# Expert feed-forward with the down products three steps behind the up products in place of two

### What does this kernel compute?

```python
x = x + layernorm(attention_over_channels(layernorm(x)))     # 16 heads of 16 channels
# then the feed-forward part, 7 routed experts with 2 chosen per token, and a shared one:
h = layernorm(x) * ...                                       # 8192 x 256
logits = h @ Wr;  top_vals, top_idx = top_k(logits, 2);  gates = softmax(top_vals)
xe = ...                                                     # tokens sent to 7 experts, 732 slots each
a = xe @ W1;  b = xe @ W3                                    # "up": 256 -> 1024, per expert
ye = (silu(a) * b) @ W2                                      # "down": 1024 -> 256
shared = (silu(h @ W1s) * (h @ W3s)) @ W2s                   # the same shape, for all tokens
x = x + layernorm(routed + shared)
```

### What was edited?

The down product of step m-3, in place of m-2, follows the up products of step m; the products that are left over at a chunk's end go behind the first three up products of the next chunk (all three behind the first one, where a held chunk follows an expert's); `act` has three buffers; the results of the chunk before are taken from the banks at step 3 in place of 2, and stored two places later. To make room in SBUF, the all-ones tile, the row of zeros and the small tiles of the closing normalization go: the identity is built in place, the zeros are written into a dead part of `wqk` by GpSimd at place 170 of the last batch, and the small tiles lie in `place_of`.

```diff
-        ones = sb("ones", [P, P])
-        zrow = sb("zrow", [P, D])
+        zrow = wqk[:, 0, :]
...
-        act = sb("act", [P, 2, GW])
+        act = sb("act", [P, 3, GW])
...
-        t_mv = [sb(f"t_mv{k}", [P, GT, 2]) for k in range(SLOTS)]
-        t_ve = [sb(f"t_ve{k}", [P, GT])[:, :] for k in range(SLOTS)]
...
+        late = lambda k, n: once(place_of)[:, k * 5 * GT + n * GT:k * 5 * GT + (n + 1) * GT]
+        t_mv = [once(place_of)[:, k * 5 * GT:k * 5 * GT + 2 * GT].rearrange("p (t w) -> p t w", w=2) for k in range(SLOTS)]
+        t_ve, t_scale, t_bias = ([late(k, n) for k in range(SLOTS)] for n in (2, 3, 4))
...
+        BEHIND = 3
+        def act_freed(c, m):
+            return OPEN + c.n * FM + (m - 1 if m < 2 else -2 if m == 2 else m - 2)
...
-        put(B - 1, 0, 0, [("indices", 200)])
+        put(B - 1, 0, 0, [("indices", 200), ("zero_row", 170)])
...
-                    if place == 6 and n > 0:
+                    if place == 2 * BEHIND + 2 and n > 0:
                         store_y(*divmod(n - 1, GB))
...
+            sp.wait_ge(zero_ok, 1)
             for j in range(NZERO):
-                sp.dma_start(y_zero[j], zrow[:, :]).then_inc(spare_out, 16)
+                sp.dma_start(y_zero[j], zrow).then_inc(spare_out, 16)
...
+            def zero_row(b, q):
+                pool.wait_ge(m_pe, b * MP + 4)
+                v.memset(zrow, 0.0).then_inc(zero_ok, 1)
...
 # ScalarE: high
-                s.activation(act_hi[:, m % 4, 0:c.w], act[:, m % 2, 0:c.w], ACT.Copy).then_inc(ahi_ok, 1)
+                s.activation(act_hi[:, m % 4, 0:c.w], act[:, m % 3, 0:c.w], ACT.Copy).then_inc(ahi_ok, 1)
 # ScalarE: body
-                    if m == (1 if hurried(prev, c) else 2) and prev is not None:
+                    if m == (1 if hurried(prev, c) else BEHIND) and prev is not None:
                         take_y(prev)
                     act_e.wait_ge(a_ps, c.n * FM + (m + 1))
-                    act_e.wait_ge(alo_ok, OPEN + c.n * FM + (m - 1))
+                    act_e.wait_ge(alo_ok, act_freed(c, m))
                     a = bank[4 if c.wide and m % 2 else 0]
-                    s.activation(act[:, m % 2, 0:c.w], a[:, 0:c.w], ACT.Silu).then_inc(silu_ok, 1)
+                    s.activation(act[:, m % 3, 0:c.w], a[:, 0:c.w], ACT.Silu).then_inc(silu_ok, 1)
...
 # TensorE: body
-                    if m >= 2:
-                        down(c, m - 2)
+                    if m >= BEHIND:
+                        down(c, m - BEHIND)
                     elif hurried(prev, c):
                         if m == 0:
-                            down(prev, FM - 2)
-                            down(prev, FM - 1)
+                            for late in range(FM - BEHIND, FM):
+                                down(prev, late)
                     elif prev is not None:
-                        down(prev, m + FM - 2)
+                        down(prev, m + FM - BEHIND)
...
 # TensorE: down_last
-                    for m in (FM - 2, FM - 1):
+                    for m in range(FM - BEHIND, FM):
```

More of the change, by code:

```diff
@@ L169, in sandwich_kernel @@
         stage_later = [flat4(xin[:, 0, :, :]), flat4(xin[:, 1, :, :]), flat4(xn[:, :, :])]
-        turned_at = lambda b, q: ((hfull[:, :, :], act[:, :, :])[q] if b == 0 and q < 2 else
+        turned_at = lambda b, q: ((hfull[:, :, :], act[:, 0:KC, :])[q] if b == 0 and q < 2 else
                                   xin[:, q % 2, :, :].rearrange("p t d -> p (t d)").rearrange("p (k n) -> p k n", k=KC))
@@ L190, in sandwich_kernel @@
         outidx = sb("outidx", [P, NG], U32)
-        t_mv = [sb(f"t_mv{k}", [P, GT, 2]) for k in range(SLOTS)]
-        t_ve = [sb(f"t_ve{k}", [P, GT])[:, :] for k in range(SLOTS)]
-        t_scale = [sb(f"t_scale{k}", [P, GT])[:, :] for k in range(SLOTS)]
-        t_bias = [sb(f"t_bias{k}", [P, GT])[:, :] for k in range(SLOTS)]
         stB = sb("stB", [P, GT, 6])
@@ L335, in sandwich_kernel @@
         y_out = [sem(f"y_out{i}") for i in range(2)]
-        spare_z = sem("spare_z")
+        zero_ok = sem("zero_ok")
         spare_out = sem("spare_out")
@@ L349, in sandwich_kernel @@
         t_out = [sem(f"t_out{i}") for i in range(TY)]
-        NCONST = 24
+        NCONST = 23
+        BEHIND = 3
+        def act_freed(c, m):
+            return OPEN + c.n * FM + (m - 1 if m < 2 else -2 if m == 2 else m - 2)
         H_LOADS = 16 * (GB - 1)
@@ L735, in _ @@
             made(v.memset(mhalf[:, :], -0.5))
-            made(v.memset(ones[:, :], 1.0))
+            made(v.memset(ident[:, :], 1.0))
             made(v.memset(onesb[:, :], 1.0))
-            made(v.memset(zrow[:, :], 0.0))
             made(v.memset(headmask[:, :, :], 1.0))
@@ L757, in _ @@
                         allow_small_or_imprecise_dtypes=True))
-            made(v.affine_select(out=ident[:, :], in_=ones[:, :], compare_op=ALU.is_equal, fill=0.0, base=0,
+            made(v.affine_select(out=ident[:, :], in_=ident[:, :], compare_op=ALU.is_equal, fill=0.0, base=0,
                                  pattern=[[-1, P]], channel_multiplier=1))
@@ L796, in u_send @@
                 return step
-            steps = {"x_stats": x_rstd, "o_stats": o_rstd, "u_stats": u_rstd,
+            def zero_row(b, q):
+                pool.wait_ge(m_pe, b * MP + 4)
+                v.memset(zrow, 0.0).then_inc(zero_ok, 1)
+            steps = {"x_stats": x_rstd, "o_stats": o_rstd, "u_stats": u_rstd, "zero_row": zero_row,
                      "u_send0": u_send(0), "u_send1": u_send(1), "u_send2": u_send(2), "u_send3": u_send(3)}
@@ L1077, in silu_ready @@
                 act_e.wait_ge(const_ok, NCONST)
-                s.activation(nothing[:, :], ones[:, 0:1], ACT.Silu)
+                s.activation(nothing[:, :], mhalf[:, 0:1], ACT.Silu)
             steps["h_first"] = h_first
@@ L1701, in low @@
                 dve.wait_ge(dn_done, OPEN + c.n * FM + (m - 3))
-                v.tensor_tensor(act_lo[:, m % 4, 0:c.w], act[:, m % 2, 0:c.w],
+                v.tensor_tensor(act_lo[:, m % 4, 0:c.w], act[:, m % 3, 0:c.w],
                                 act_hi[:, m % 4, 0:c.w].bitcast(F32), ALU.subtract).then_inc(alo_ok, 1)
@@ L1725, in body @@
                     dve.wait_ge(b_ps, OPEN + c.n * FM + (m + 1))
-                    v.tensor_tensor(act[:, m % 2, 0:c.w], bank[(4 if c.wide and m % 2 else 0) + 1][:, 0:c.w],
-                                    act[:, m % 2, 0:c.w], ALU.mult).then_inc(act_ok, 1)
+                    v.tensor_tensor(act[:, m % 3, 0:c.w], bank[(4 if c.wide and m % 2 else 0) + 1][:, 0:c.w],
+                                    act[:, m % 3, 0:c.w], ALU.mult).then_inc(act_ok, 1)
                     ending = nxt is None and m == FM - 1
```

### Where does the old version spend its time?

One profiled execution on the slowest core, in us unless ns is written; L12 is line 12 of the kernel. 1 busy time (PEld: TensorE's weight loads), 2 busy tenths in 40 slices (PEclk: granted clock), 3 DMA queues, 4 the chain that ended last, 5 costly groups with the idle time before them and its releaser, 6 DMA issues.

```text
span 1126.2 us, 19510 instructions
## 1 busy us (share of the span) xinstructions
PE 1059.0 (94%) x6863; PEld 961.8 (85%) x6863; DVE 656.7 (58%) x1714; ACT 504.6 (45%) x895; POOL 387.6 (34%) x347
## 2 busy tenths in 40 slices
PE   7998999999969999989997899999999999999994
PEld 6887888887858888878875789999999999999874
DVE  7668763787643578643775333546364554646586
ACT  3343453443424344433453233535455454535485
POOL 3112651115710114630116521335344433311376
PEclk9999999999989999989999989999999999999998
DMA  8222551144610234540134214425152533315699
GB/s 277 102 95 76 157 180 58 56 150 126 222 46 1 76 116 138 178 169 38 57 131 151 76 46 139 121 51 149 30 140 47 127 84 85 83 24 153 215 235 180
DMA packets 47229, 129.15 MB, mean 115 GB/s; under 512 B 10276, under 2 KB 17576, under 8 KB 47152
## 3 DMA queue, kind: packets, MB, share of 16 engines
q1 hardware_dynamic: 28656, 92.83, 24.6%
q0 software_dynamic: 18496, 35.35, 13.6%
HBM read 73.72 MB, written 54.40 MB: 114 GB/s over the span
## 4 chain that ended last, share of the span: by engine, by line
PE 78%; DVE 9%; issue 5%; POOL 3%; another core or an unknown queue 3%; ACT 1%; DMA 1%; DVEq 0%; SPq 0%; POOLq 0%; ACTq 0%
PE bank L1128 24%; PE bank L1130 23%; PE bank L1129 23%; PE bank L1147 3%; POOL out_dram L898 2%; POOL sb_t_scale L903 1%; DVE sb_act_lo L1702 1%; DVE sb_act L1726 1%; PE bank L1254 1%; PE bank L1307 1%; PE bank L1177 1%; PE bank L1207 1%; PE bank L1266 1%; DVE sb_wup_lo L1458 1%
## 5 line engine op out<-in xcount | busy, mean ns | idle before, releaser
L1726 DVE TENSOR_TENSOR sb_act<-bank,sb_act 128x512 f32<-128x512 f32 (+2 forms) x240 | 148.7, 619 | 380.4 <-PE bank L1130 302.4
L1128 PE MATMUL bank<-sb_h_hi,sb_wup_lo 128*128 128x512 f32 (+2 forms) x960 | 355.7, 371 | 3.7 <-issue 2.5
L1129 PE MATMUL bank<-sb_h_lo,sb_wup_hi 128*128 128x512 f32 (+2 forms) x960 | 350.6, 365 | 1.7 <-issue 1.7
L1130 PE MATMUL bank<-sb_h_hi,sb_wup_hi 128*128 128x512 f32 (+2 forms) x960 | 350.9, 366 | 1.2 <-issue 1.2
L1053 ACT ACTIVATE sb_act<-bank 128x512 f32<-128x512 f32 (+2 forms) x240 | 129.7, 541 | 434.3 <-PE bank L1130 321.9
L1128 PE MATMUL bank<-sb_wdn_hi,sb_act_lo 128*128 128x256 f32 (+1 forms) x848 | 248.1, 293 | 17.4 <-DVE sb_act_lo L1702 13.4
L1129 PE MATMUL bank<-sb_wdn_lo,sb_act_hi 128*128 128x256 f32 (+1 forms) x848 | 240.5, 284 | 0.4 <-issue 0.4
L1130 PE MATMUL bank<-sb_wdn_hi,sb_act_hi 128*128 128x256 f32 (+1 forms) x848 | 240.6, 284 | 0.0
L1130 PEld LDWEIGHTS bank<-sb_h_hi,sb_wup_hi 128*128 128x128 f32 x960 | 181.1, 189 | 25.6 <-issue 2.9
L1128 PEld LDWEIGHTS bank<-sb_h_hi,sb_wup_lo 128*128 128x128 f32 x960 | 181.7, 189 | 23.1 <-issue 4.3
L1129 PEld LDWEIGHTS bank<-sb_h_lo,sb_wup_hi 128*128 128x128 f32 x960 | 181.7, 189 | 20.4 <-issue 3.3
(11 more groups left out here) (265 smaller groups left out, 1243.2 us busy)
## 6 DMA issues: line engine op xcount, KB each, us to landing
sb_xin<-in_L_ffn_W_dram SPq DMA_DIRECT2D x28, 512.0 KB
sb_x<-in_L_attn_x_dram SPq DMA_DIRECT2D x16, 512.0 KB
out_dram<-sb_x SPq DMA_DIRECT2D x16, 512.0 KB, 3.7
sb_xin<-in_L_attn_x_dram SPq DMA_DIRECT2D x14, 512.0 KB, 4.5
sb_xin<-in_x_turned_dram SPq DMA_DIRECT2D x14, 512.0 KB, 4.1
y_scratch<-sb_ysb SPq DMA_DIRECT2D x14, 512.0 KB
sb_xn<-in_L_ffn_W_dram SPq DMA_DIRECT2D x14, 512.0 KB
hT_scratch<-sb_hr SPq DMA_DIRECT2D x12, 512.0 KB
```

Of the source, the lines that this page charges most:

```text
L1128: t_.matmul(o, a_lo, b_hi, start=start, stop=False, skip_group_check=True)
L1129: t_.matmul(o, a_hi, b_lo, start=False, stop=False, skip_group_check=True)
L1130: return t_.matmul(o, a_hi, b_hi, start=False, stop=stop, skip_group_check=True)
L1726: v.tensor_tensor(act[:, m % 2, 0:c.w], bank[(4 if c.wide and m % 2 else 0) + 1][:, 0:c.w], act[:, m % 2, 0:c.w], ALU.mult).then_inc(act_o ...
```

### What were the times without the change?

| | |
|---|---|
| time, median of 3 (lowest to highest) | 1091.64 us (1090.05 to 1092.12) |
| span of the profiled execution | 1126.2 us |
| TensorE matmul busy | 1059.0 us (94%) |
| TensorE weight loads busy | 961.8 us (85%) |
| VectorE busy | 656.7 us (58%) |
| ScalarE busy | 504.6 us (45%) |
| GpSimd busy | 387.6 us (34%) |
| DMA | 129.15 MB, mean 115 GB/s |
| share of TensorE in the chain that ended last | 78% |

### What was expected?

Until about 1040 us TensorE was taken as the bound, and from 1070 us GpSimd's chain. Gains and losses of 5.2 + 0.5 - 1.4 - 1.0 = 3.3 us took 1091.6 to 1088.3 us, range 1083.0 to 1092.5.

### What happened to the run time?

The edit hardly moved the run time (-0.15%).

| | before | after |
|---|---|---|
| time, median of 15 runs (lowest to highest) | 1091.64 us (1089.41 to 1093.33) | 1089.91 us (1088.26 to 1091.51) |
| ratio after to before, 95% interval | | 0.9985 (0.9978 to 0.9991) |
| span of the profiled execution | 1126.2 us | 1087.4 us |
| TensorE matmul busy | 1059.0 us | 1047.9 us |

The change is worth 1.7 us, 0.15%. The spans don't show that size: the profiled execution of before had VectorE stand still several times for nothing in the program, so a second profile of the same kernel was taken. It is the one to compare with, and stands first in the experiments.

A forecast was written before the change was run, and what follows sets the result against it.

The forecast's parts named there:

- The low part's waits vanish: At TensorE's down products: 13.4 us in 14 waits for the activation's low part should nearly go with one more step.
- They are worth 5.2 us, of it 2 us for the one of 4.5 us: Gain from low-part waits: 1.2 us early, 2 us short ones from 560 us on, 2 us the 4.5 us one.
- halving its worth: The long wait's gain discounted by half, 1.0 us off, because the profiled execution is longer than the timed ones.
- The early waits, counted as 1.2 us of gain: Low-part waits before 560 us, 3.1 us in all, were counted as 1.2 us of gain.
- the forecast's own rule for a long wait: Next up product still waits for VectorE's multiply; a long wait shrinks about 0.7 us in narrow chunks, 2 us in wide.
- The third buffer lets Silu start sooner, 0.5 us: In crowded places, the third `act` buffer lets Silu start before the old low part is done: perhaps 0.5 us gained.
- The first chunk loses 1.4 us: First chunk's third up product has no down product behind it; Silu and multiply stand open, 1.4 us lost.
- The end gains nothing, since the chain is GpSimd's: The 3.8 us of low-part waits at the end gain nothing, as the chain from 1070 us is GpSimd's.
- The strongest way to slower: Wait moves whole to next up product; first-chunk TensorE gap delays attention chain, ending near 1094.5 us; slower had chance 0.11.
- The 1094.5 us: The whole kernel's time, approximately, if the strongest way to slower came true.

### Why the prediction came out as it did

The forecast was 1088.3 us (1083.0 to 1092.5), 3.3 us faster; measured were 1089.91 us and 1.7 us. Direction and range held, the size was half of the forecast, and the change of 0.15% fell in the class within 0.2%, which had been given 0.33 against 0.56 for more. The reason was for the most part another one: of the terms of the sum the largest was far too high, and a gain that was in no term took its place. That the time came out in the range is in part luck.

**Main cause.** The measured gain comes mainly from a wait that the forecast did not price. In the eighth chunk TensorE's down product 0 waited 2.4 us for ScalarE to empty the result banks, because ScalarE's queue had a normalization just ahead of it that itself waited 3.8 us for VectorE; in two of three profiles with that wait, 3.4 us at half clock followed, which cost about 1.8 us more. The change moves the first down product and the emptying one step later, and the wait is gone: in the traces the changed kernel gains 2.4 us in that chunk (49.00 to 46.61 us), and the next largest gain, from the second chunk to the last of the experts, is 0.8 us. Its up products keep 1.8 us of lead through the experts' chunks, of which 1.1 us is down products put off. Moving that one down product in the old kernel, with nothing else changed, gave 0.9983 (0.9974 to 0.9993), the whole change 0.9985 (0.9978 to 0.9991). Part of that gain seems to be the clock's: with the product moved, 3 of 12 timed runs had a mean granted clock below 0.995, in place of 9 of 17 for the old kernel, whose low runs took 2.3 us more than its high ones; among the high runs alone the moved product is worth 0.6 us. These counts are small, so the split is not settled.

**The low part's waits vanish: right.** They went from 8.2 us in a second profile of the old kernel (13.4 us in the first) to 0.7 us.

**They are worth 5.2 us, of it 2 us for the one of 4.5 us: wrong, and the step of the sum that failed.** The wait of 4.5 us belonged to a standstill of VectorE in the first profile and was absent in the second; halving its worth was too little. The early waits, counted as 1.2 us of gain, turned into a loss. Of the 2.6 us in the second chunk, 1.7 us passed to the next up products (1.3 us for Silu, 0.4 us for the multiply), much as the forecast's own rule for a long wait had it. More was lost at a Gram product, where 1.4 us of wait became 3.6: TensorE reached it 3.2 us earlier, and its input from VectorE came only 1.0 us earlier. The second chunk took 50.16 us after against 48.70 before. The 1.2 us between 500 and 720 us stood against counting products that waited 2.3 us in place of 0.9. TensorE ran ahead of VectorE and met it at the next thing that VectorE makes.

**The third buffer lets Silu start sooner, 0.5 us: in part.** Alone it cut ScalarE's waits from 70.9 to 18.3 us and no gain shows, 1.0005 (0.9995 to 1.0014). With the distance of three it was worth 0.8 us in the twelfth chunk, by the traces (44.14 against 44.97 us). With the distance alone the kernel took 0.9997 (0.9986 to 1.0009) of before.

**The first chunk loses 1.4 us: about half.** TensorE skips a down product of 1.44 us there and came only 0.7 us ahead (from 0.31 to 1.05 us between the starts of step 2 and step 4), so 0.7 us were lost. (The forecast's 1.4 us is the down product; the Silu and multiply that it named add up to 1.3 us.)

**The end gains nothing, since the chain is GpSimd's: the chain was right, the conclusion too kind.** Taken one step later, the results of the first held chunk stood on ScalarE behind six tiles of the closing normalization, the first of which waited 1.5 us for VectorE; TensorE's wait for the banks grew from 1.4 to 4.4 us and 6.8 us at half clock followed. VectorE's multiplies waited for that late ScalarE (1.3 us) and then for the late TensorE (1.3 us), its statistics behind them came late, and GpSimd's closing stores took 43.7 us after against 41.7 before. With the results taken early again in that chunk alone, they took 41.7 us, and the kernel 1087.98 us, 0.9971 (0.9961 to 0.9981) of before.

**The strongest way to slower**, the wait passing whole to the next up product, came in part: 1.7 us of the 2.6 us in the second chunk did. Other waits passed to products of the attention and of the routing, and at the end a longer wait for the banks came up. The 1094.5 us that the forecast gave it were not worked out from its terms. With the first Gram product of the second batch moved two places later, the changed kernel took 1087.91 us, 0.9963 (0.9951 to 0.9976) of before, though its trace shows only 0.6 us of that in the chunks concerned.

What stays open: a timed run's mean clock doesn't say where in it the clock was low, so that the lower clock of the old kernel's slow half lies behind the 2.4 us wait is argued from two profiles and not shown; so is how much of the 1.7 us it makes. Where the Gram product's move got most of its gain is open as well.

### What carries over to other kernels?

When a producer is behind, giving its consumer more distance moves the wait to the next thing that the same producer makes; count a wait as gained only up to that point. A change of pipeline depth also moves everything tied to a step, here the emptying of the result banks: look at what each in-order queue has ahead of it at the new step, in every stage, since that moved more time than the waits that were aimed at (2.4 us won in one chunk, a wait of 4.4 us with half clock behind it in another). Where work is put off, a mark on the other work shows a lead that isn't all gain: count what has been put off at each mark. When a profiled span is some 3% above the timed runs, take a second profile before pricing its longest waits.

### What did the runs show of the hardware?

A wait of TensorE of 2.4 us was followed by 3.4 us at the lower of its two clocks in two profiles and by none in a third, at the same place of the same instructions; the 4.4 us wait near the end was followed by 6.8 us. The first profile of the old kernel was 38.1 us longer than the second (1126.2 against 1088.1 us): VectorE's multiply stood idle for 35.1 us in six pieces that the profile puts down to a remote cause, and it did so in no other profile here. The two lines are VectorE's waits in that first profile, with what it waited for:

```profile
DVE sb_act L1726 <- remote: 35.1, 6, 10.4
...
DVE sb_place_of L1647 <- remote: 5.9, 1, 5.9
```
